# Scan without zero products, and residuals centred from partial sums in an eight-stage hybrid network

### What does this kernel compute?

```python
x = L0_attn_a_hidden_states
x = x + _L0_attn_a_ref(_layernorm(x), ...)    # "delta": conv, delta rule (solve, scan), mix
x = x + _L0_ffn_ref(_layernorm(x), ...)       # "ffn0":  rope attention + routed ffn
x = x + _L0_attn_b_ref(_layernorm(x), ...)    # "causal"
x = x + _L0_ffn_ref(_layernorm(x), ...)       # "ffn1"
x = x + _L1_attn_a_ref(_layernorm(x), ...)    # "band" (a band of 16, and one global query)
x = x + _L1_ffn_ref(_layernorm(x), ...)       # "moe0"
x = x + _L1_attn_b_ref(_layernorm(x), ...)    # "window"
x = x + _L1_ffn_ref(_layernorm(x), ...)       # "moe1"

# inside _L0_ffn_ref
x = _rmsnorm(src + sa, norm1_w)               # sa: the attention's output
out = x + (shared + routed).reshape(Bb, Tt, C)
return _rmsnorm(out, norm2_w)
```

### Which lines change?

The scan loses its four zero products a step. The barrier at the end of a part goes where the next part is `route`, or the norm of `ffn1`, `moe1`, `causal` or `band`. In the causal and window attentions, the residual takes in the output products of the first groups early (three groups in causal, two in window); that partial residual is centred, and the remaining groups are multiplied by a centred copy of their output weights into the same bank, beside the plain product. After `route`, the centring of `xT` and of the ffn's result are summed in one bank. After rope attention the residual is added on TensorE by an identity product. The folded norms read the centred bank instead of making their own centring product. The addition of the ffn's result moves from GpSimd to VectorE. The diff, cut to its core:

```diff
         def _(pe):
             def norm(kind):
-                fill(FILL_X)
-                mm(mi[:, :], center[:, :], xT[:, :]).then_inc(sig["centered"], 1)
+                if kind not in FOLDED:
+                    fill(FILL_X)
+                    mm(mi[:, :], center[:, :], xT[:, :]).then_inc(sig["centered"], 1)
                 fill(FILL_SQUARE)
...
+        FOLDED = ("ffn1", "moe1", "causal", "band")
+        OUT_FIRST = {"cb": 3, "wi": 2}
+        def joined(n):
+            nxt = parts[n + 1] if n + 1 < len(parts) else (None, None)
+            return nxt[1] == "route" or (nxt[1] == "norm" and nxt[0] in FOLDED)
...
-                eng.drain().then_inc(part_done, 1)
-                eng.wait_ge(part_done, 4 * (n + 1))
+                if not joined(n):
+                    eng.drain().then_inc(part_done, 1)
+                    eng.wait_ge(part_done, 4 * barriers(n))
...
                 def project_out(g):
                     if g == 0:
                         pe.wait_ge(*due("max_done", UNITS))
+                        if kind == "rope":
+                            mm(six[0], ident[:, :], h, stop=False)
                     pe.wait_ge(*due("cn_ready", g + 1))
-                    m = mm(six[0], w[pre + "_wo"][:, g * P:(g + 1) * P], cn[:, g, :], start=(g == 0), stop=(g == G - 1))
-                    if g == G - 1:
+                    first = 0 if kind == "rope" else OUT_FIRST[pre]
+                    if first and g >= first:
+                        m = mm(six[1], centered_wo[pre][:, g - first, :], cn[:, g, :], start=False, stop=(g == G - 1))
+                        if g == G - 1:
+                            m.then_inc(sig["centered"], 1)
+                    m = mm(six[0], w[pre + "_wo"][:, g * P:(g + 1) * P], cn[:, g, :],
+                           start=(kind != "rope" and g in (0, first)), stop=(g in (first - 1, G - 1)))
+                    if g in (first - 1, G - 1):
                         m.then_inc(sig["out_ready"], 1)
+                def center_first(pre):
+                    pe.wait_ge(*due("part_added", 1))
+                    pe.wait_ge(wo_centered, 1)
+                    mm(six[1], center[:, :], xT[:, :], stop=False)
...
                 sum_weights(G - 1)
+                if kind != "rope":
+                    center_first(pre)
                 fill(FILL_TAIL[0])
                 spread_sums(G - 1)
...
                 norm_sums(1)
+                mm(six[1], center[:, :], xT[:, :], stop=False)
                 norm_spread(1)
-                fill(FILL_ROUTE[3])
+                fill(FILL_TAIL[1])
+                pe.wait_ge(*due("r2_ready", 1))
+                mm(six[1], center[:, :], r2, start=False).then_inc(sig["centered"], 1)
...
             def scan(kind):
-                    for _ in range(FILL_FIRST):
-                        mm(banks[:, 4, P:L], zeros_b[:, 0:P], zeros_b[:, P:L], start=False, stop=False)
                     pe.wait_ge(*due("u2_ready", i + 1))
                     mm(su, kt_all[r, t, :], u2[r, t % 2, :], start=False, stop=False).then_inc(sig["su_ready"], 1)
-                    for _ in range(FILL_STATE):
-                        mm(banks[:, 0, P:L], zeros_b[:, 0:P], zeros_b[:, P:L])
...
         # VectorE
+            def center_output(pre, n):
+                wo = w[pre + "_wo"].rearrange("p (g n) -> p g n", g=G)[:, OUT_FIRST[pre]:, :]
+                mean = wo_mean[:, 0:G - OUT_FIRST[pre]]
+                dve.tensor_reduce(mean, wo, AX.X, ALU.add).then_inc(wo_summed, 1)
+                dve.wait_ge(wo_summed, n)
+                dve.scalar_tensor_tensor(centered_wo[pre], bc(mean, 2, P), -1.0 / P, wo, ALU.mult, ALU.add)\
+                    .then_inc(wo_centered, 1)
...
+                if kind != "rope":
+                    dve.wait_ge(*due("out_ready", 1))
+                    dve.tensor_tensor(xT[:, :], xT[:, :], six[0], ALU.add).then_inc(sig["part_added"], 1)
                 invert_sums(G - 1)
                 divide(G - 1)
-                dve.wait_ge(*due("out_ready", 1))
-                if kind == "rope":
-                    dve.tensor_tensor(xf, h, six[0], ALU.add)
-                else:
+                if kind != "rope":
+                    dve.wait_ge(*due("out_ready", 2))
+                    dve.wait_ge(*due("part_added", 1))
                     dve.tensor_tensor(xT[:, :], xT[:, :], six[0], ALU.add)
...
             def route(kind):
+                dve.wait_ge(*due("squared", 1))
+                dve.tensor_copy(xf, six[0]).then_inc(sig["xf_ready"], 1)
                 inverse(NT, cx[:, 0:NT], 1e-6)
...
+                dve.wait_ge(*due("r2_ready", 1))
+                dve.tensor_tensor(xT[:, :], xT[:, :], r2, ALU.add)
...
         # GpSimd
-            def route(kind):
-                pool.wait_ge(*due("r2_ready", 1))
-                pool.tensor_tensor(xT[:, :], xT[:, :], r2, ALU.add)
```

More of the change, by code:

```diff
@@ L238 @@
         va_ready=1, p_ready=32, cs_ready=4, km_pool=8),
-    "route": dict(var_ready=2, rstd_ready=2, gate_ready=1, mid_ready=4, wT_ps=1, wbc_ready=8, expert_done=8, inverse_step=6,
+    "route": dict(xf_ready=1, var_ready=2, rstd_ready=2, gate_ready=1, mid_ready=4, wT_ps=1, wbc_ready=8, expert_done=8, inverse_step=6,
         inverse_ready=2, fl_ready=1, gate_step=19, w_ready=1, glu_done=4, wT_ready=1, hw_ready=8, y2_ready=1,
@@ L242 @@
     "attend causal": dict(proj_ready=8, s1_ready=64, v_ready=1, mt_ready=4, s2_ready=32, pv_done=16, sums_ready=4, rinv_ready=4,
-        out_ready=1, split_ready=8, max_done=64, mx_step=4, mst_ready=4, qa_ready=4, rc_step=4, rc_ready=4,
+        out_ready=2, part_added=1, split_ready=8, max_done=64, mx_step=4, mst_ready=4, qa_ready=4, rc_step=4, rc_ready=4,
         cn_ready=4, t_ready=8, km_act=8, va_ready=1, p_ready=32, cs_ready=4, km_pool=8),
@@ L252 @@
         e_ready=16, inv_step=24, norm_ready=8, scaled=8, mask_ready=8, pt_ready=16, pt_done=16, et_ready=4, et_done=4,
-        ctx_ready=4, cs_ready=4, gx_done=4, weighed=16, gsum_ready=4, ginv_step=4, cn_ready=4, out_ready=1),
+        ctx_ready=4, cs_ready=4, gx_done=4, weighed=16, gsum_ready=4, ginv_step=4, cn_ready=4, out_ready=2, part_added=1),
 }
@@ L434, in hybrid_network @@
         cl_m, cl_c, cl_o = W.take(H), W.take(2), W.take(1)
+        centered_wo = {"cb": Arena(work, 13100).take(1, P)}
+        wo_mean = Arena(work, 13100 + P).take(G)
         W = Arena(work)
@@ L452, in hybrid_network @@
         negtop = W.take(2, 1)
+        centered_wo["wi"] = W.take(2, P)
         W = Arena(work, stage_temps)
@@ L472, in hybrid_network @@
         r2 = W.take(L)
+        assert W.at <= 13100
         loop_names = """centered ln_squared ln_copied ln_var ln_deviation_ready ln_inverse_ready ln_inverse_step inverse_step ln_rstd ln_done squared var_ready deviation_ready inverse_ready rsx_ready rstd_ready rc_step
@@ L480, in hybrid_network @@
             s1_ready max_done mt_ready qa_ready s2_ready p_ready pv_done cs_ready sums_ready rc_ready rinv_ready
-            cn_ready out_ready cl_proj cl_evac cl_step cl_ps cl_act
+            cn_ready out_ready part_added xf_ready cl_proj cl_evac cl_step cl_ps cl_act
             fl_ready gate_ready gate_step gate_act w_ready wT_ps wT_rounded wT_ready mid_ready silu_ready glu_done wbc_ready early_ready
@@ L491, in hybrid_network @@
         sig = loop_sems
-        loaded_norm, loaded_solve, loaded_mix, loaded_late, stored, prepared, prep_act, state_zero, down_loaded, part_done, zeroed, values_clear, masks_rounded, tiles_set = (
+        loaded_norm, loaded_solve, loaded_mix, loaded_late, stored, prepared, prep_act, state_zero, down_loaded, part_done, zeroed, values_clear, masks_rounded, tiles_set, wo_summed, wo_centered = (
             sem(n) for n in ("loaded_norm", "loaded_solve", "loaded_mix", "loaded_late", "stored", "prepared", "prep_act",
                              "state_zero", "down_loaded", "part_done", "zeroed", "values_clear",
-                             "masks_rounded", "tiles_set"))
+                             "masks_rounded", "tiles_set", "wo_summed", "wo_centered"))
         counted = {}
@@ L513, in hybrid_network @@
             elif s[:3] == "ffn":
-                parts += [("rope", "attend"), ("rope", "route")]
+                parts += [("rope", "attend"), (s, "route")]
             elif s[:3] == "moe":
@@ L518, in hybrid_network, with barriers, centered_in @@
                 parts.append((s, "attend"))
+        FOLDED = ("ffn1", "moe1", "causal", "band")
[3 more added lines that the diff above has]
+            return nxt[1] == "route" or (nxt[1] == "norm" and nxt[0] in FOLDED)
+        def barriers(n):
+            return sum(not joined(i) for i in range(n + 1))
+        def centered_in(kind):
+            return six[1] if kind in FOLDED else mi
         MOE_DIFF = 15
@@ L525, in hybrid_network @@
         FILL_SOLVE, FILL_MIX, FILL_KEYS = (6, 9, 9, 3, 2), (3, 17, 18, 8, 3, 3, 2), 9
-        FILL_FIRST, FILL_STATE = 1, 3
```

(45 more changed lines are left out.)

### Where does the old version spend its time?

How to read it: one execution, slowest core, us unless ns; L and a number is a source line. 1 busy time by engine, 2 the same in 40 slices (tenths; PEclk the granted TensorE clock), 3 DMA queues, 4 the chain that set the end, 5 groups by cost and what they waited for, 6 DMA issues and landing times.

```text
span 942.4 us, 10489 instructions; the slowest of 8 cores (933.5 to 942.4 us)
## 1 busy us (share of the span) xinstructions
PE 873.0 (93%) x4075; PEld 454.2 (48%) x4075; DVE 448.0 (48%) x883; ACT 325.9 (35%) x497; POOL 100.8 (11%) x119
## 2 busy tenths in 40 slices
PE   7987999997999989999999989899999998789998
PEld 3576844443444333565344433476444444553443
DVE  1165522224588253664387535364342327834322
ACT  1353210131446531455246640454502236434121
POOL 0074500003100000100010000110100033100000
PEclk7989955589899999999999999999999999999999
DMA  7930000000000000000000000200000000000000
GB/s 183 269 135 1 2 0 1 1 0 1 0 1 1 1 1 0 1 2 1 1 1 0 1 0 1 89 2 1 1 1 0 1 1 1 1 1 1 1 0 11
DMA packets 10406, 16.83 MB, mean 18 GB/s; under 512 B 3890, under 2 KB 6964, under 8 KB 9844
## 3 DMA queue, kind: packets, MB, share of 16 engines
q1 hardware_dynamic: 10356, 16.16, 5.9%
HBM read 15.89 MB, written 0.26 MB: 17 GB/s over the span
## 4 chain that ended last, share of the span: by engine, by line
PE 62%; DVE 13%; issue 5%; ACT 5%; POOL 2%; POOLq 0%; ACTq 0%; PEldq 0%; DVEq 0%
PE banks L645 58%; DVE work L1622 5%; ACT L2045 2%; ACT work L2045 1%; ACT sq L2045 1%; PE banks L792 1%; POOL work L2438 1%; PE banks L752 1%; POOL km L2489 1%; PE banks L798 0%; POOLq L608 0%; DVE hT L1500 0%; PE banks L680 0%; PE banks L921 0%; DVE delta L1990 0%
## 5 line engine op out<-in xcount | busy, mean ns | idle before, releaser
L2045 ACT ACTIVATE work<-banks 128x512 f32<-128x512 f32 (+8 forms) x266 | 175.5, 679 | 287.0 <-PE banks L645 276.1
L645 PE MATMUL banks<-work,weights 128*128 128x512 f32 (+3 forms) x440 | 207.1, 596 | 3.3 <-DVE work L1824 2.5
L645 PE MATMUL banks<-zeros_b 128*128 128x512 bf16 (+2 forms) x543 | 142.1, 377 | 3.0 <-DVEq L2013 1.8
L645 PE MATMUL banks<-delta 128*128 128x128 f32 (+7 forms) x700 | 121.4, 346 | 11.8 <-DVE delta L1924 8.2
L1622 DVE TENSOR_REDUCE work<-banks 128x1 f32<-128x512 f32 (+3 forms) x192 | 113.3, 620 | 28.6 <-PE banks L645 27.5
L645 PEld LDWEIGHTS banks<-work,weights 128*128 128x128 f32 (+2 forms) x440 | 78.6, 188 | 96.6 <-issue 82.9
L645 PEld LDWEIGHTS banks<-delta 128*128 128x128 f32 (+2 forms) x700 | 90.0, 211 | 49.7 <-issue 32.9
L645 PE MATMUL banks<-km,qs 128*128 128x512 f32 (+5 forms) x224 | 94.4, 447 | 7.8 <-DVE work L1622 2.6
L1890 DVE TENSOR_TENSOR work<-work,banks 128x512 f32<-128x512 f32 x64 | 44.0, 688 | 100.5 <-ACT work L2045 76.9
L645 PEld LDWEIGHTS banks<-zeros_b 128*128 128x128 bf16 x543 | 52.3, 106 | 74.7 <-issue 47.7
L645 PE MATMUL banks<-hT,weights 128*128 128x512 f32 x156 | 81.3, 630 | 6.7 <-POOLq L608 3.9
(11 more groups left out here) (259 smaller groups left out, 766.2 us busy)
## 6 DMA issues: line engine op xcount, KB each, us to landing
weights<-in_mo_gate SPq DMA_DIRECT2D x1, 2048.0 KB
weights<-in_mo_up SPq DMA_DIRECT2D x1, 2048.0 KB
weights<-in_mo_down SPq DMA_DIRECT2D x1, 2048.0 KB, 7.7
weights<-in_ff_w SPq DMA_DIRECT2D x1, 1024.0 KB
delta<-in_de_taps SPq DMA_DIRECT2D x1, 768.0 KB, 6.5
delta<-in_levels SPq DMA_DIRECT2D x1, 320.0 KB, 5.5
delta<-in_band_qk SPq DMA_DIRECT2D x1, 320.0 KB
delta<-in_band_kq SPq DMA_DIRECT2D x1, 320.0 KB
```

Source lines behind the costliest of these rows:

```text
L645: return pe.matmul(o, lhsT, rhs, start=start, stop=stop, skip_group_check=True)
L2045: return act.activation(o, i, fn, **k)
```

### How long did it take before?

| | before |
|---|---|
| time, median of 3 runs | 947.21 us |
| the profiled execution | 944.19 us |
| span of its slowest core (core 2) | 942.4 us |
| TensorE (PE) busy | 873.0 us, 93% of the span |
| VectorE (DVE) busy | 448.0 us, 48% |
| ScalarE (ACT) busy | 325.9 us, 35% |
| GpSimd (POOL) busy | 100.8 us, 11% |
| products of zeros, all | 142.1 us, 543 of them |
| mean granted clock of TensorE, core 2 | 0.935 |

### Faster or slower?

Change in run time: -2.6%.

The kernel takes 921.95 us (median of 4 runs), before 946.25 us (one run was added to the three, median of 4): ratio 0.9735, 95% interval 0.9685 to 0.9786, so it is faster.

What follows compares the result with a forecast made beforehand. The prediction took TensorE, busy all the time, to bound the kernel in the scan. Savings of 16.5 us there and 6 us at the seams, about 23 us of 947, gave 924 us, range 914 to 938.

Steps and rivals of the forecast that it cites:

- Its two terms: Savings of 16.5 us in the scan and 6 us at the seams between parts, together about 23 us.
- The scan was bound by TensorE's queue, not by the recurrence: In the scan, TensorE is always busy; three zero products behind the state product cost 0.60 us a step.
- The zero product ahead of the state product: In each of 16 scan steps, without it the state product could start 0.43 us earlier.
- The seams after attention: At two seams the square starts 2.0 us earlier, less 1 us for added centring work: 1 us each.
- The seams after route: At two seams, GpSimd's residual sum and its barrier go, saving 1.4 us each.
- The seams from rope attention to route: At two seams, the residual sum leaves VectorE, saving its size, 0.7 us each.
- The rival: After the scan the clock stays at half through the mixing, adding 25 us: about 949 us; chance of slower 0.04.

### Why was the prediction right, and where it was wrong?

**The outcome.** The change saved 24.3 us (946.25 to 921.95). The main cause is the removal of four zero products from each of the 16 scan steps: with that edit alone the scan took 43.2 us instead of 64.2 us, as in the whole change. The prediction said 924 us and named the scan as the larger part, and both held. Its two terms did not: 16.5 us for the scan measured 21.0, and 6 us for the seams measured about nothing (their stages, of window only its tail, sum to 1.0 us more than before, 1.15 us of it in band). That the total came within 2 us is luck: one term was 4.5 us too small and the other some 6 us too large, and the 3.3 us that the whole change saved beyond the scan lie in the mixing and in window attention ahead of its tail, whose lengths vary by 3 us and more between cores that run the same code.

**The scan was bound by TensorE's queue, not by the recurrence.** Right. TensorE counted as busy all of the time (10.00 of 10.00 us), at a granted clock of 0.50, and three zero products stood between VectorE's state update and the next step. The prediction took 0.60 us a step, 9.6 us, for these. With only the zero product ahead of the state product removed, the scan took 53.3 us, and with all four removed 43.2 us: the three behind it cost 10.1 us.

**The zero product ahead of the state product.** In each step one zero product stood right ahead of the product that adds to the state. The prediction priced it at the 0.43 us that it held the queue, 6.9 us in all. Removing it alone gave 64.2 - 53.3 = 10.9 us. This is the term that was mis-sized. It rested on one rule, that taking a product out moves the later ones up by its own length. That held where the products ahead of it contract over all 128 rows: with all four zero products out, the third and fourth of a tile's four steps went from 3.93 and 3.94 us to 2.88, 1.05 us each, against the 1.03 predicted. The step the prediction had read was a second step, with own scores in it (keys times queries within the tile, each over one head's 32 rows), and that went from 4.09 to 2.36 us, 1.73 us; the first steps went from 4.08 to 2.74, 1.34 us. The state product contracts over 32 rows, and so do the own scores ahead of it. Without a product over all rows between them they run beside each other when their rows differ: in a second step of the changed kernel the two own scores and the state product start within 0.014 us, while in a first step, where one head's rows are also the state product's, the state product starts 0.58 us after the two. The test was to trade the heads between the two steps: the step of 2.36 us moved from the second place to the first and 2.74 us went to the second. The Trainium skill, "TensorE: Matmul & The Clock Gate", Part 3 (Packing small matmuls), says that several small products can run concurrently in the array, each in its own group of 32 rows and columns, and that a weight load overlaps running products only where the row groups differ. The trace agrees: the step with the same number and shapes of products takes 2.36 us where all their rows differ and 2.74 us where two share them. That the rows decide, and not the PSUM banks that go with each head, is argued and was not tested apart.

**The seams after attention.** The prediction said that the square could start 2.0 us earlier, less 1 us for the added products, so 1 us for each of two. In causal attention it does: from VectorE's last reciprocal of the attention to the square 4.29 us instead of 5.37. In window attention it doesn't: from the last group of small products to the square 6.86 us instead of 6.31, since the centring product (1.13 us in the records) and two centred products (1.02 us each) now stand in that queue. The prediction's 1 us for what joins the tail was too little there, although it had named the second centred product. And behind the square, the output product, the three zero products at the attention's end and the three at the norm's start are in one queue in both stages, since the barrier that kept them apart in time is gone. The squares' sums wait behind them. In the changed kernel, moe1's square starts at 815.62 and the sums at 817.57, 1.95 us later; before, 842.88 and 843.53, 0.65 us later. The causal part took 0.9 us less (82.0 to 81.1) and the part behind it 1.1 us more (97.3 to 98.4); moe1 took 1.3 us more (99.55 to 100.83). With those six zero products left out, the two parts fell to 97.4 and 99.8 us. So the six zero products cost 1.0 of the 1.1 us and 1.0 of the 1.3 us. The step that failed is that the prediction ended its count at the square and not at the sums, and in the window stage also its price for the products added ahead of the square.

**The seams after route.** Predicted 1.4 us each, measured 1.0 (7.23 to 6.22 us), in both places. The direction and the mechanism hold: GpSimd's sum and a barrier left the chain, and one more product on the ffn's result came in.

**The seams from rope attention to route.** Predicted 0.7 us each, measured a loss of 0.1 us in ffn0. The prediction counted the sum that leaves VectorE and forgot the product with the identity that replaces it. That one stands in the attention's tail too, in TensorE's queue ahead of the output products. With it left out, the part took 102.8 us instead of 103.6, and 0.7 us less than the 103.5 of before: the predicted gain, which the new product took back.

**The rival.** The prediction feared that the clock would stay low behind a less busy scan, for about 949 us. It did not: the mixing took 31.2 to 34.4 us on the cores of the changed kernel, and 31.3 to 34.5 us before. Short and long ones occur in both, and with the heads traded, at the same short scan, seven of eight cores took 34.4 us. So the 2.4 us by which the median of the mixing fell in this pair of profiles are not put down to the change.

**What stays open.** The band part took 66.8 us instead of 65.6 on seven of eight cores. Five us of it run at a granted clock of 0.66 there, where the profile of before has 1.00. The part was 65.6 us on six of eight cores when the six zero products in the seams after causal and window attention were left out, though nothing in band itself differed. The dip thus hangs on when something happens and not on what band does; what decides it, the shifted load of expert weights or only the time, was not tried.

### What carries over to other kernels?

A zero product that is to keep TensorE's clock up delays whatever stands behind it in the queue. Look whether the granted clock is in fact up in that stretch; in the scan it was 0.50 with the zero products and without them, and they cost a third of it.

When a barrier goes, follow the in-order queue of the engine behind it to the next wait, not to the first instruction that starts earlier: what filled the gap before is now in the way. When work moves from one engine to another at the end of a stage, count both sides, as it only pays if the new place isn't in the tail too.

When a queue is priced from a timeline, check over which rows each product contracts. Removing one can free more than its own length: here 0.68 us a step on average for a product that held the queue 0.43 us.

### What did the hardware show that was not expected?

At a granted clock of 0.50, the five fp32 products of a scan step took 2.50, 2.35 or 1.94 us, by what the pair ahead of the state product contracted over: all 128 rows, 32 rows each with the state product's own among them, or 32 rows each apart from the state product's. Each head's scores also have a PSUM bank of their own, so rows and banks aren't told apart.

The scan ran at 0.50 with TensorE busy 40.00 of 40 us (zero products put back) and with 34.07 of 40 us (taken out). The windows of the first, a run of the changed kernel with the zero products back:

```profile
130.00:170.00 40.00, 40.00 (x139) 18.97 (x138) 7.71 (x28) 0.56 (x2) 0.00 (x0) 0.50 0.00 0
```

Whatever set the clock there, zero products of 128x384 in bf16 did not lift it.
